# The last destination blocks of the pair stage: groups of 2, 1, 1, 1 blocks in place of 2, 2, 1

## The chip, the cores and the metric

The kernel runs on one core of a Trainium2 chip. The metric is the device time of one launch in microseconds, from the first to the last instruction of the core; lower is better. The engines are TensorE (PE), VectorE (DVE), ScalarE (ACT), GpSimd (POOL) and SyncE (SP). SP, ACT and POOL also issue DMA transfers, each into a queue of its own (q1 for SP, q10 for ACT, q0 for POOL), and all queues share the core's 16 DMA engines.

## The reference

Four graph layers run one after the other over 3125 nodes with 256 features and the same 50,000 edges (sorted by destination). The first is the one that the pair stage belongs to:

```python
h = jnp.maximum(_layernorm(x, axis=-1), 0.0)
msgs = edge_vals[:, None] * x[edge_col]                  # of layer 0, on h
agg = jax.ops.segment_sum(msgs, edge_row, num_segments=n)
h = (1.0 + eps[0]) * x + agg
h = _bn_relu(h @ W1 + b1, g1, be1)
h = _bn_relu(h @ W2 + b2, g2, be2)
...
x = x + ...                                              # the layer's result is added
```

Layers 1 and 2 sum weighted and unweighted neighbours of the same graph, and layer 3 is graph attention with four heads. In all of them the sum over edges is a product with a matrix of 3125 x 3125.

## The kernel before

The kernel turns the edge list into two dense matrices: for each destination and source the sum of the edge weights, and the number of edges. The 3125 nodes are 25 blocks of 125. At the start the tensor `pairs` in HBM (for each destination and source a weight and a count, both f32, interleaved) is filled with zeros, and POOL scatters the 50,000 merged edges into it, 125 at a time, in 100 rounds of four indirect DMAs (line 711). As the edges are sorted by destination, the blocks become complete one after the other; a block takes about four rounds. POOL counts `rounds_done`.

The **pair stage** reads `pairs` back while the scatter still runs. `SIZES` says how many destination blocks are read together, and each group is cut into five parts of 625 sources; a group and a part make a **unit**, in the order of `PUNITS`. The groups are numbered from 0: before, groups 0 to 4 have four blocks each, group 5 has blocks 20 and 21, group 6 blocks 22 and 23, and group 7 block 24. For each unit, in this order on every engine:

- SP loads the unit from `pairs` into R (line 496). The first unit of a group waits until the scatter has done the rounds that the group's last block needs (`rneed`, computed by DVE at lines 1625 to 1629). A unit of up to two blocks takes one of four slots of R, a larger one two, and a load waits until PE and DVE have finished with the slot.
- PE multiplies the features H with the unit's weights (line 894, and line 899 where a block meets its own sources; these matmuls are written `L894`, `L899`), in two chunks of 375 and 250 sources, and transposes weights and counts of each of the five source blocks into PSUM (line 914).
- DVE adds the products to the sum in Fb (line 1672), sums the counts (line 1683) and, in the last group alone, takes statistics (line 1652).
- ACT copies the transposed blocks from PSUM to two staging buffers, weights as f32 and counts as uint16 (lines 1338 and 1339), and after the first of the five blocks issues the stores of the unit before it, of weights to `wt_d` (line 1324) and of counts to `ct_d` (line 1327). A stored row of a source has 125 values for each block of the group, and each DMA has 640 such rows.

PE writes a transposed block only when ACT has emptied the PSUM buffer of two blocks earlier (`tr_ev`). After the last unit DVE finishes the statistics, ACT normalises, PE does the second product of layer 0 (line 797), and layers 1 and 2 read `wt_d` from line 536 on, when all stores have landed. A 1 MB load of W31 (line 521) is issued behind the last load of a unit.

Of the kernel before, what the change touches and what calls it, by code (L numbers as in the profile page):

```python
# [33 lines left out]
NMG = EC // MG  # L34
# [4 lines left out]
CHUNKS = [[(0, 4 * Q), (4 * Q, 4 * Q), (8 * Q, 4 * Q), (12 * Q, Q)], [(0, 4 * Q), (4 * Q, 4 * Q), (8 * Q, 4 * Q)]]  # L39
MGROUPS = [[(0, 4), (4, 4), (8, 4), (12, 1)], [(0, 4), (4, 4), (8, 4)]]  # L40
PAIRS_OF = [[(b, min(2, nj - b)) for b in range(0, nj, 2)] for j0, nj in HALF]
SIZES = [4, 4, 4, 4, 4, 2, 2, 1]
PG = [(sum(SIZES[:g]), SIZES[g]) for g in range(len(SIZES))]
PARTS = 5
PB = NB // PARTS
PW = PB * Q
LCHUNKS = [(0, 3 * Q), (3 * Q, 2 * Q)]
PUNITS = [(g, part) for g in range(len(SIZES)) for part in range(PARTS)]

# [69 lines left out]
def gnn_stack(nc, x, src, dst, edge_weight, eps0, W01, b01, g01, be01, W02, b02, g02, be02,  # L119
              W11, b11, W12, b12, Wl1, bl1, root_idx, W2, b2, W31, as31, ad31, b31, gnw, gnb, gnms,  # L120
              W32, as32, ad32, b32, out):
    with ExitStack() as ctx:
        sems = {}

        def S(name):
            if name not in sems:
                sems[name] = ctx.enter_context(nc.semaphore(name))
            return sems[name]

        def sb(name, shape, dt=F32):  # L130
            return ctx.enter_context(nc.sbuf_tensor(name, shape, dt))
# [19 lines left out]
        PT = sb("PT", [128, 4 * 4 * Q])  # L151
# [91 lines left out]
        S0 = 2816 + 4 * PW  # L243
        spans = B[:, S0:S0 + 4 * ECC]
        touch = B[:, S0 + 4 * ECC:S0 + 8 * ECC].rearrange("p (k t) -> p k t", k=4)
        landed = PT[:, 800:800 + NMG]
        rwait = B[:, S0 + 8 * ECC:S0 + 10 * ECC].rearrange("p (k t) -> p k t", k=2).bitcast(I32)
        CW = EA * Q
        src_i = Fb[0:ECC, 0:CW].bitcast(I32)
# [1241 lines left out]
        def _(dve):  # L1491
# [163 lines left out]
            for i, (g, part) in enumerate(PUNITS):  # L1655
# [9 lines left out]
                for c, (o, w) in enumerate(LCHUNKS):  # L1665
                    for k in range(KT):
# [6 lines left out]
                        else:  # L1673
                            cp(z, ps[:, n % 4, 0:w]).then_inc(S("l0_ev"), 1)
                        if g == len(SIZES) - 1:
                            if (part, c, k) != (0, 0, 0):
# [569 lines left out]
```

## Time and profile before

| what | us |
|---|---|
| median of 3 runs (lowest, highest) | 3699.06 (3691.95, 3702.07) |
| span of the profiled execution | 3699.5 |
| PE busy | 3370.1 (91%) |
| DVE busy | 2307.1 (62%) |
| ACT busy | 841.0 (23%) |
| POOL busy | 802.9 (22%) |
| stores on q10 | 52480 packets, 60.01 MB |

The profiled execution's span is also its time, and it stands 0.4 us above the median. Its pair stage runs from about 300 to 872 us; what follows it waits for it. Starts in the rows below are microseconds from the span's start. A queue's share in the DMA view is the time that its packets took, as a share of all 16 engines; shares of several queues can add up to a little more than 100%.

### The profile page before, as it was taken

What the parts mean: (1) busy time and instruction counts of PE and PEld (TensorE: products, weight loads), DVE (VectorE), ACT (ScalarE), POOL (GpSimd) and SP (SyncE); (2) the same over time, 40 slices, a digit from 0 to 9 for tenths busy, and PEclk for the clock granted to TensorE, in tenths of its full rate; (3) what the DMA queues carried; (4) which work ended last, traced back from release to release, by engine and by line L of the source; (5) the groups of instructions that cost most, each with busy time, mean ns of one, the idle gap of its engine ahead of it and who ended that gap; (6) DMA issues with size and microseconds to landing.
All of it is one profiled execution on the core that took longest, in us unless ns stands there. A gap on an engine that the chain in (4) does not pass through costs nothing. (4 is left out here: it accounts for less than half of the span.)

```text
span 3699.5 us, 34277 instructions
## 1 busy us (share of the span) xinstructions
PE 3370.1 (91%) x12633; PEld 1924.8 (52%) x12633; DVE 2307.1 (62%) x3045; ACT 841.0 (23%) x1111; POOL 802.9 (22%) x652
## 2 busy tenths in 40 slices
PE   6999867687999999999929999999999999997998
PEld 6897646464555455455524444444444444464444
DVE  9972322236111102343698888888888899968987
ACT  0103322234100000133112222222222223242222
POOL 3788888870000000000011111111111100010000
PEclk9999988898999999999959999999999999998999
DMA  9999978896343444321455555555555432284422
GB/s 354 366 278 237 283 169 242 219 256 144 126 132 125 132 136 132 111 80 53 123 169 142 131 128 123 135 118 130 135 119 132 111 97 67 60 295 145 123 63 68
DMA packets 279137, 572.59 MB, mean 155 GB/s; under 512 B 93394, under 2 KB 157672, under 8 KB 276922
## 3 DMA queue, kind: packets, MB, share of 16 engines
q1 hardware_dynamic: 140777, 432.89, 36.8%
q0 software_dynamic: 85712, 77.51, 13.3%
q10 hardware_dynamic: 52480, 60.01, 6.0%
q8 instruction: 100, 1.64, 0.2%
q14 instruction: 68, 0.55, 0.0%
HBM read 365.44 MB, written 204.87 MB: 154 GB/s over the span
## 5 line engine op out<-in xcount | busy, mean ns | idle before, releaser
L1202 PE MATMUL ps<-R,B 125*128 125x500 f32 x2800 | 1092.9, 541 | 33.3 <-DVE R L2118 27.3
L1202 PEld LDWEIGHTS ps<-R,B 125*128 125x128 f32 x2800 | 503.3, 190 | 595.7 <-issue 551.6
L711 POOL DMA_INDIRECT pairs<-w x400 | 618.7, 1547 | 195.3 <-issue 142.7
L1041 PE MATMUL ps<-R,H 125*128 125x500 f32 (+1 forms) x1400 | 543.4, 543 | 15.1 <-ACT H L1299 7.6
L1426 ACT ACTIVATE R<-R,asc 125x1625 f32<-125x1625 f32 (+1 forms) x200 | 320.2, 1601 | 989.1 <-DVE R L2105 989.1
L2105 DVE SCALAR_TENSOR_TENSOR R<-H,asc 125x1625 f32<-125x1625 f32 (+1 forms) x200 | 368.9, 1846 | 143.9 <-PE ps L1209 113.4
L2118 DVE SCALAR_TENSOR_TENSOR R<-R 125x1625 f32<-125x1625 f32 (+1 forms) x250 | 444.9, 1779 | 0.0
L1041 PEld LDWEIGHTS ps<-R,H 125*128 125x128 f32 x1400 | 253.5, 191 | 284.0 <-issue 281.0
L894 PE MATMUL ps<-R,H 125*128 125x375 f32 (+1 forms) x1000 | 304.4, 452 | 95.5 <-DMA R<-pairs 95.1
L1672 DVE TENSOR_TENSOR Fb<-Fb,ps 128x250 f32<-128x250 f32 (+1 forms) x140 | 67.2, 480 | 360.7 <-PE ps L894 278.0
L741 POOL DMA_DIRECT2D den_d<-R x138 | 119.2, 863 | 794.5 <-DVE R L2118 766.1
L1202 PE MATMUL ps<-R,H 125*128 125x500 f32 (+1 forms) x700 | 273.8, 547 | 19.1 <-DVE R L2118 17.3
L894 PEld LDWEIGHTS ps<-R,H 125*128 125x128 f32 x1000 | 187.3, 195 | 172.9 <-DMA R<-pairs 95.8
L1041 PE MATMUL ps<-R,B 125*128 125x500 f32 (+1 forms) x700 | 266.8, 538 | 1.6 <-ACT R L1383 0.9
L1913 DVE SCALAR_TENSOR_TENSOR Fb<-R,asc,Fb 125x1625 f32<-125x1625 uint16 (+1 forms) x144 | 265.1, 1841 | 0.0
L724 POOL DMA_DIRECT2D Fb<-ct_d x9 | 4.9, 545 | 987.6 <-PE ps L994 764.6
L1202 PEld LDWEIGHTS ps<-R,H 125*128 125x128 f32 x700 | 125.9, 192 | 160.3 <-issue 131.0
L1041 PEld LDWEIGHTS ps<-R,B 125*128 125x128 f32 x700 | 126.9, 190 | 140.6 <-issue 139.4
L914 PE MATMUL ps<-ident,R 125*125 125x125 f32 x1250 | 172.0, 286 | 27.8 <-ACT B L1339 18.4
L1562 DVE SCALAR_TENSOR_TENSOR R<-ps,Fb,R 125x500 bf16<-125x500 f32 (+3 forms) x400 | 190.9, 536 | 2.3 <-PE ps L838 2.3
L914 PEld LDWEIGHTS ps<-ident,R 125*125 125x125 f32 x1250 | 162.4, 197 | 48.2 <-ACT B L1339 23.2
L849 PE MATMUL ps<-Fb,R 125*125 125x4 bf16 x1000 | 128.3, 248 | 18.4 <-DVE R L1562 15.8
(316 smaller groups left out, 3039.6 us busy)
## 6 DMA issues: line engine op xcount, KB each, us to landing
pairs<-R SPq DMA_DIRECT2D x25, 3200.0 KB
R<-ct_d SPq DMA_DIRECT2D x162, 406.2 KB, 3.5
R<-pairs SPq DMA_DIRECT2D x25, 2500.0 KB
R<-ct_d SPq DMA_DIRECT2D x162, 375.0 KB, 3.2
R<-wt_d SPq DMA_DIRECT2D x50, 812.5 KB, 4.4
R<-wt_d SPq DMA_DIRECT2D x50, 750.0 KB, 4.2
den_d<-R POOLq DMA_DIRECT2D x75, 312.5 KB, 5.6
den_d<-R POOLq DMA_DIRECT2D x75, 250.0 KB, 4.8
```

The source lines that it names most:

```text
L711: pool.indirect_dma_start(pairs, bass.IndirectOffsetOnAxis(ap=key_u[:, c:c + 1], axis=0), val[:, c, :], None, compute_op=ALU.add)\
L741: pool.dma_start(den_d[a][k % 2], TT[q % TR][:, 8 * Q:w], accum_op=ALU.add).then_inc(S(f"den_sum{a}"), 16)
L849: last = mm(ps[0:Q, 4 + t % 2, c * 4:(c + 1) * 4], TW[c0][:, c * Q:(c + 1) * Q], vals[:, t * SC + c0, :], start=c0 == 0 and c == 0, stop=c ...
L894: last = mm(ps[:, n % 4, 0:w], H[0:Q, j0 + m, k * 128:(k + 1) * 128], pair_rows_at(i)[0:Q, m, o:o + w, 0], start=m == 0, stop=m == nb - 1 ...
L914: last = tr(ps[0:Q, 4 + 2 * (n % 2) + t, m * Q:(m + 1) * Q], pair_rows_at(i)[0:Q, m, b * Q:(b + 1) * Q, t], ident[0:Q, 0:Q])
L1041: last = mm(ps[:, bank, at:at + w], rows[0:Q, j, f * 128:(f + 1) * 128], TL[q % TS][0:Q, o:o + w], start=j == 0 and at == 0, stop=j == NB ...
L1202: last = mm(ps[:, bank, at:at + w], rows[0:Q, j, f * 128:(f + 1) * 128], TT[q % TR][0:Q, o:o + w], start=j == 0 and at == 0, stop=j == NB ...
L1426: a(t, t, ACT.Exp, bias=s2).then_inc(S("l3_exp"), 1)
L1562: stt(TW[c][:, b * CW + lo:(b + 1) * CW], ps[0:Q, (t % 2) * 2 + b, lo:CW], k, TRI[:, 0:CW - lo], ALU.is_equal, ALU.mult, accum_out=later[0 ...
L1913: stt(dst, t, score, dst, ALU.min, ALU.max).then_inc(S(name), 1)
L2105: stt(TT[q % TR][0:Q, 0:w], u[0:Q, 0:w], s8, u[0:Q, w:2 * w], ALU.add, ALU.max).then_inc(S("l3_a"), 1)
L2118: stt(t, t, 1.0, lc, ALU.min, ALU.mult).then_inc(S("l3_t"), 1)
```

## The change

The list of group sizes gets one more entry: blocks 22 and 23 form two groups of one instead of one group of two. Everything that is derived from the list follows (45 units instead of 40). As `rsel` then has nine rows of 100 instead of eight, the constant row `landed`, which lay behind them, moves within PT.

```diff
-SIZES = [4, 4, 4, 4, 4, 2, 2, 1]
+SIZES = [4, 4, 4, 4, 4, 2, 1, 1, 1]
 PG = [(sum(SIZES[:g]), SIZES[g]) for g in range(len(SIZES))]
...
-        landed = PT[:, 800:800 + NMG]
+        landed = PT[:, 1100:1100 + NMG]
```

On SP the difference is in the loads of blocks 22 and 23, the last but one group before (`R<-pairs` is a unit's load, `rneed` the number of rounds to wait for; in brackets the semaphores waited for):

```order
 L488 TENSOR_LOAD rneed
 L488 ISA x2
-L496 DMA R<-pairs 128x2x1250 [waits rounds_done,deg_done,tr_pe,l0_pe]
-L496 DMA R<-pairs 128x2x1250 [waits deg_done,tr_pe,l0_pe] x4
+L496 DMA R<-pairs 128x1250 [waits rounds_done,deg_done,tr_pe,l0_pe]
+L496 DMA R<-pairs 128x1250 [waits deg_done,tr_pe,l0_pe] x4
+L488 TENSOR_LOAD rneed
+L488 ISA x2
+L496 DMA R<-pairs 128x1250 [waits rounds_done,deg_done,tr_pe,l0_pe]
+L496 DMA R<-pairs 128x1250 [waits deg_done,tr_pe,l0_pe] x4
 L488 TENSOR_LOAD rneed
 L488 ISA x2
```

Five loads of two blocks have become ten of one, and each of the two blocks waits for its own rounds of the scatter, where both waited for those of block 23.

On ACT, among the copies of group 6, a unit's last and the next unit's first copies stood as follows before the change (R and PT, or B, are the staging buffers, and the two DMAs are the stores of the unit before):

```order
L1339 ACTIVATE B<-ps 125x250
L1338 ACTIVATE R<-ps 125x250 [waits tr_pe,planes_st0]
L1339 ACTIVATE PT<-ps 125x250
L1324 DMA wt_d<-B 128x5x250 [waits tr_ev]
L1327 DMA ct_d<-B 128x5x250
L1338 ACTIVATE R<-ps 125x250 [waits tr_pe]
```

At the same place in the program there now stands this:

```order
L1339 ACTIVATE B<-ps 125x125
L1338 ACTIVATE R<-ps 125x125 [waits tr_pe,planes_st0]
L1339 ACTIVATE PT<-ps 125x125
L1324 DMA wt_d<-B 128x5x125 [waits tr_ev]
L1327 DMA ct_d<-B 128x5x125
L1338 ACTIVATE R<-ps 125x125 [waits tr_pe]
```

Each store has as many rows as before (128 x 5), each half as long, and there are five more pairs of stores.

## Rows read from the trace of the kernel before

**Rows 1.** Busy time by stage: engines, granted clock (PEclk), DMA share, GB/s.
```profile
core 0: us, PE busy (x) PEld busy (x) DVE busy (x) ACT busy (x) POOL busy (x), PEclk, DMA share, GB/s
680.00:754.00 74.00, 72.15 (x374) 56.29 (x375) 23.74 (x29) 24.38 (x47) 61.81 (x41) 0.97 1.06 293
...
800.00:845.00 45.00, 38.51 (x185) 29.30 (x186) 16.73 (x27) 14.33 (x47) 15.16 (x10) 0.92 1.13 273
845.00:872.00 27.00, 21.17 (x100) 15.58 (x98) 19.32 (x45) 10.54 (x51) 0.00 (x0) 0.94 1.07 205
```

**Rows 2.** Order of time on PE, 680 to 926 us: start, length, idle before.
```profile
680.43 7.30 PE L894 MATMUL ps<-R,H 125*128 125x375 f32 x16 [43.32 <-DMA R<-pairs]
...
798.40 1.08 PE L914 MATMUL ps<-ident,R 125*125 125x125 f32 x8
800.61 2.91 PE L894 MATMUL ps<-R,H 125*128 125x375 f32 x8 [1.13 <-DMA R<-pairs]
...
811.50 2.04 PE L914 MATMUL ps<-ident,R 125*125 125x125 f32 x8 [3.95 <-ACT B L1339]
813.34 4.67 PE L894 MATMUL ps<-R,H 125*128 125x375 f32 x8
...
829.86 2.81 PE L894 MATMUL ps<-R,H 125*128 125x375 f32 x8
...
837.19 1.49 PE L894 MATMUL ps<-R,H 125*128 125x375 f32 x4
...
845.42 1.49 PE L894 MATMUL ps<-R,H 125*128 125x375 f32 x4
...
849.44 1.50 PE L894 MATMUL ps<-R,H 125*128 125x375 f32 x4
...
861.29 1.12 PE L914 MATMUL ps<-ident,R 125*125 125x125 f32 x4 [4.03 <-ACT B L1339]
...
871.55 0.63 PE L914 MATMUL ps<-ident,R 125*125 125x125 f32 x4
876.84 23.87 PE L797 MATMUL ps<-R,wA 128*128 128x500 f32 x56 [4.66 <-ACT R L1353]
...
925.93 4.31 PE L1041 MATMUL ps<-R,H 125*128 125x500 f32 x5 [7.58 <-ACT H L1299]
```

**Rows 3.** Issues of stores on ACT's queue: start, length.
```profile
804.81 5.95 ACTq L1327 DMA_DIRECT2D ct_d<-B  x1
...
826.35 0.55 ACTq L1327 DMA_DIRECT2D ct_d<-PT  x1
...
855.83 4.92 ACTq L1327 DMA_DIRECT2D ct_d<-PT  x1
```

**Rows 4.** Order of time on SP's queue, in four stretches.
```profile
794.80 5.11 SPq L496 DMA_DIRECT2D R<-pairs  x4
...
827.33 18.65 SPq L496 DMA_DIRECT2D R<-pairs  x4
...
850.04 0.89 SPq L521 DMA_DIRECT2D w<-in_L_gnn_W  x1
...
882.14 1.61 SPq L536 DMA_DIRECT2D R<-wt_d  x3
```

**Rows 5.** DMA view of 776 to 795 us: packets, MB, share.
```profile
q10 hardware_dynamic: 4043, 2.98, 75.3%
```

**Rows 6.** DMA view of 858 to 874 us.
```profile
q10 hardware_dynamic: 5344, 1.98, 95.5%
```

**Rows 7.** DMA view of 795 to 818 us.
```profile
q1 hardware_dynamic: 1088, 5.12, 60.5%
```

**Rows 8.** Waits from 800 to 872 us: in total, times, longest.
```profile
PE ps L914 <- ACT B L1339: 10.0, 7, 4.0
```

**Rows 9.** Order of time on POOL, the scatter's last issue.
```profile
816.35 1.54 POOL L711 DMA_INDIRECT pairs<-w  x1 [0.30 <-DMA pairs<-w]
```

## The prediction

> **What bounds the kernel now.** I read the busy time by stage first: the change touches only the pair stage, and what comes behind it starts when the stage ends. From 680 to 754 us PE is busy 72.15 of 74.00 us; from 800 to 845 only 38.51 of 45.00, and from 845 to 872 only 21.17 of 27.00. No other engine is near full there, while the DMA share stands at 1.06, 1.13 and 1.07 in all three [rows 1]. So PE bounds the groups of four, and something else, with full DMA engines, the end of the stage.
>
> The order of time on PE says what. At 680.43 it has waited 43.32 us for a load, that is, for the scatter. From then on it has a backlog and waits for a load only once: 1.13 us at 800.61, where blocks 22 and 23 begin [rows 2]. Block 24 begins at 845.42 with no wait, although the scatter's last indirect DMA is issued at 816.35 [rows 2, 9] and the first four loads of block 24 start at 827.33 [rows 4]. The last block is ready before PE is. The waits that cost are others: 3.95 us at 811.50 and 4.03 us at 861.29, both for ACT [rows 2], together 8 of the 10.0 us that PE waits there for that buffer [rows 8]. ACT was not computing then. Its issue of a store, 0.55 us at 826.35, took 5.95 us at 804.81 and 4.92 us at 855.83 [rows 3]. I read these two as a full store queue: the stores go out faster than the DMA engines carry them off, and ACT, PE's only way to empty PSUM of transposes, is held. After the first hold PE is also slower for a moment: 8 transposes take 2.04 us where 1.08 is usual, 8 matmuls 4.67 instead of 2.81 [rows 2]; the mean granted clock of that stretch is 0.92, so PE fell from 2.4 to 1.2 GHz behind the idle time [rows 1].
>
> **The change, part by part.** Five units of two blocks go, ten units of one come.
>
> *The wait for blocks 22 and 23 goes.* SP issues four loads at once from 794.80 us, when the scatter has passed block 23 [rows 4]. Block 22 alone is passed about four rounds earlier: 16 indirect DMAs of 1.54 us plus 0.30 us of idle time [rows 9], 29 us, so about 765 us. PE ends group 5 at 798.40 + 1.08 = 799.48 [rows 2] and goes on without the 1.13 us. Block 23 keeps its release near 795 us and is needed only after five units, so it is not waited for. Gain: 1.1 us.
>
> *PE's own work grows.* A clean two-block unit lasts 837.19 - 829.86 = 7.33 us; the one in which blocks 22 and 23 meet their own sources, 845.42 - 837.19 = 8.23. A one-block unit lasts 849.44 - 845.42 = 4.02 us [rows 2]. Ten of these with twice half of the extra 0.90 make 41.1 us, and five two-block units 37.55. Loss, if nothing held PE: 3.6 us. ACT's copies and DVE's adds keep their count per unit and so also double, but DVE is busy 19.32 of 27.00 us and ACT 10.54 even in group 7 [rows 1]; they stay beside PE. The ninth small row in `rneed` is one more DVE instruction on one partition, long before; nothing waits for it later than the scatter itself.
>
> *DMA work grows.* A unit's stores are as many packets as before, whatever the group's width. From 776 to 795 us the stores are of two-block units: 4043 packets in 75.3% of 16 engines over 19 us [rows 5], that is 0.753 x 19 x 16 / 4043 = 56.6 ns each. From 858 to 874 us nearly all are of one-block units: 0.955 x 16 x 16 / 5344 = 45.7 ns each [rows 6]. Half the bytes thus save only a fifth of the time. The kernel's 40 units have 52480 packets (profile table), 1312 each: 1312 x 56.6 / 16 = 4.64 us of all engines for a two-block unit, 3.75 for a one-block unit. Loads: 5.12 MB took 60.5% of 23 us [rows 7], 2.72 us per MB, so 3.48 us for 1.28 MB and 1.74 for 0.64. One two-block unit is 8.12 us of DMA, two one-block units 2 x (3.75 + 1.74) = 10.98. Five times the difference is 14.3 us, and at the share of about 1.1 that the queues reach together [rows 1] 13.0 us.
>
> On the same point the Trainium skill (DMA: Bandwidth & Descriptors, Specifications) asks for pieces of at least 512 bytes and says that smaller ones cost a read, a change and a write. Stored weights go from 1000 to 500 bytes here, so they fall below that line. By that rule a halved piece might be no cheaper at all, and the sum would be that of rival 3 below; the rows above show it cheaper by a fifth, and I keep theirs.
>
> *What of this is on the path.* Group 6 lasts from 799.48 to 845.42 us, 45.9 us [rows 2]. The three answers:
> - If the holds go away with the burst of loads and no new ones come, blocks 22 and 23 take 41.1 us, a gain of 4.8; block 24 takes 5 x 4.02 + 0.45 = 20.6 us instead of 872.18 - 845.42 = 26.8 [rows 2], a gain of 6.2. Together -11.0 us.
> - If every added microsecond of DMA work lies on the path, +13.0 us, less what the earlier loads of block 22 take out of the full stretch (at most three, 5.2 us).
> - If one-block units go at the pace that the five before have, 26.8 / 5 = 5.35 us each, the ten last 53.5 us: +7.6 us.
>
> I take the last, since it is measured on the same unit with its stores, loads and holds, and it is near the DMA work of a unit, 5.49 / 1.1 = 5.0 us. The 1 MB of W31 [rows 4], 2.8 us of DMA at the rate above, made that stretch slower and comes only once; on the other side three of its five loads were issued before it began (the fourth issue ends at 845.98) [rows 4], which made it faster by as much as 5 us of DMA. The two about cancel.
>
> *What comes behind.* The last stores land later by about as much as PE ends later. Line 536 starts at 882.14 us [rows 4], PE needs it at 925.93 us [rows 2]: over 40 us of cover, so this costs nothing. The rest of the kernel moves by the sum and keeps its length.
>
> **Sum.** 53.5 - 45.9 = +7.6 us on the path; the removed wait and the longer PE work are inside it. The profiled execution of before has 3699.5 us, 0.4 above the median, so 3699.06 + 7.6 = 3706.7, about 3707 us.
>
> **The rivals.**
> 1. *The holds go away (the other side).* The stall at 804.81 us comes ten microseconds after four loads that were released together [rows 3, 4]. With block 22 released 29 us earlier its loads follow one another as slots come free, and a store queue that never fills never holds ACT. For it: from 776 to 795 us q10 took only 75.3%, and no loads ran beside it [rows 5], so there was room. Against it: the second hold, at 855.83, comes without such a burst [rows 3], in the regime in which there would now be three times as many units. It decides if the one-block units run at 4.02 us: -11.0 us, 3688 us. With one hold of the two left, about 6 us with its slow clock, it is 3694.
> 2. *All DMA work is on the path and the queue stays full to the end.* +13 us, 3712 us; ACT's last stores are issued ahead of its first step for the normalisation, so a hold there would go to the path as well, 4 to 5 us [rows 3]: up to 3716.
> 3. *Store packets don't get cheaper when they get shorter*, in the mixture with loads: 56.6 ns for both sizes. Then two one-block units cost 2 x (4.64 + 1.74) = 12.76 us against 8.12, and five times 4.64 over 1.1 are +21 us: 3720 us. The shorter packets of the trace, in the same queue, speak against it [rows 6]. The rule of the Trainium skill above would do this here, if the added read ate the halved write.
> 4. *The change does nothing for the end*, because the scatter's last round sets it through block 24. Before, it does not: the first load of block 24 starts at 827.33 us and PE comes to it at 845.42 [rows 2, 4]; in the changed kernel it could only if PE came there 14 us earlier, which rival 1 at its best does not give (799.5 + 41.1 = 840.6). No chance.
>
> **How the numbers follow.** My forecast, one-block units between 4.7 and 5.6 us, gives +1 to +10 us: chance 0.60. Rival 1 with one hold left or none: 0.17, of which 0.04 is beyond -0.3% (11.1 us; a change of less than 0.3% is about what a measurement of this kernel can't tell from none). Rival 2: 0.18, and rival 3: 0.05; of the two some 0.18 is beyond +11.1 us. Faster 0.04, same 0.78, slower 0.18. The range of 3695 to 3714 leaves out the far halves of rivals 1 and 2 and rival 3, about 0.17 together; the forecast's own range is 3700 to 3709.
>
> **What would show it.** q10 has 45 x 1312 = 59040 packets. PE goes from block 21 to block 22 with no wait for a load, at about 799.5 us, and SP's first load of block 22 is issued before 790 us. The fifteen one-block units last about 80 us, PE's last transpose is at about 880 us instead of 872, and there are at least two issues of line 1327 of over 3 us among them. The last part of the stage, from PE's last transpose to line 797 and to the first product of line 1041, keeps its length to 1 us. Wrong would be: one-block units at 4.0 us without holds (rival 1), the last transpose beyond 885 us (rivals 2 and 3), or a difference that arises outside 680 to 930 us.

## The result and the profile after

The changed kernel takes 3705.38 us (median of 9 runs, 3702.72 to 3710.10), the kernel before 3698.70 us on the same chip (9 runs, 3691.95 to 3702.07). The medians are 6.7 us apart. The ratio of all the runs is 1.0024 [1.0015, 1.0032], which is 8.9 us, between 5.5 and 11.8. So the kernel is slower, by less than the 0.3% (11.1 us) that the prediction takes for none; only the end of the interval goes beyond it. The profiled execution of after is the fastest of its nine (3702.72 us, span 3701.0), that of before stands near its median; so the two spans differ by 1.5 us only, and what follows compares lengths inside the stage.

The table of queues on the page (packets, MB, share of 16 engines), and the busy time by stage, columns as in [rows 1]:

```profile
q10 hardware_dynamic: 59040, 60.01, 5.8%
```

```profile
680.00:754.00 74.00, 72.59 (x380) 56.63 (x379) 24.29 (x30) 26.01 (x50) 61.89 (x40) 0.98 1.03 288
754.00:795.00 41.00, 33.94 (x182) 26.62 (x181) 16.31 (x26) 14.23 (x47) 33.99 (x22) 1.00 1.16 273
795.00:850.00 55.00, 42.78 (x190) 29.92 (x189) 26.53 (x52) 20.16 (x100) 17.00 (x11) 0.94 1.14 205
850.00:875.00 25.00, 19.89 (x97) 14.23 (x95) 19.82 (x46) 10.51 (x54) 0.00 (x0) 1.00 1.10 215
```

The stage has the same limits as before: PE is busy 98% of the time with groups of four, 78% from 795 to 850 us (42.78 of 55.00), where the DMA share is 1.14. The bytes are the same, the packets of q10 are the 59040 that were worked out.

The order of time on PE, to be set beside [rows 2]; its rows of L894 are the first matmuls of group 4 and of blocks 22, 23 and 24:

```profile
677.25 7.91 PE L894 MATMUL ps<-R,H 125*128 125x375 f32 x16 [44.23 <-DMA R<-pairs]
...
794.09 1.08 PE L914 MATMUL ps<-ident,R 125*125 125x125 f32 x8
795.01 1.49 PE L894 MATMUL ps<-R,H 125*128 125x375 f32 x4
...
808.15 0.83 PE L914 MATMUL ps<-ident,R 125*125 125x125 f32 x4 [0.91 <-ACT PT L1339]
...
813.90 0.83 PE L914 MATMUL ps<-ident,R 125*125 125x125 f32 x4 [1.38 <-ACT B L1339]
...
821.09 0.83 PE L914 MATMUL ps<-ident,R 125*125 125x125 f32 x4 [2.38 <-ACT B L1339]
821.75 2.31 PE L894 MATMUL ps<-R,H 125*128 125x375 f32 x4
...
838.37 0.83 PE L914 MATMUL ps<-ident,R 125*125 125x125 f32 x4 [2.79 <-ACT B L1339]
...
850.08 1.50 PE L894 MATMUL ps<-R,H 125*128 125x375 f32 x4
...
864.58 0.83 PE L914 MATMUL ps<-ident,R 125*125 125x125 f32 x4 [2.52 <-ACT B L1339]
...
874.06 0.63 PE L914 MATMUL ps<-ident,R 125*125 125x125 f32 x4
879.34 23.37 PE L797 MATMUL ps<-R,wA 128*128 128x500 f32 x56 [4.66 <-ACT R L1353]
...
928.01 7.41 PE L1041 MATMUL ps<-R,H 125*128 125x500 f32 x16 [7.57 <-ACT H L1299]
```

At 795.01 there is no wait for a load any more. Blocks 22 and 23 last from 794.09 + 1.08 = 795.17 to 850.08, 54.9 us, where they had 45.9 [rows 2]: 9.0 us more. Block 24 ends at 874.06 + 0.63 = 874.69, 24.6 us after 26.8: 2.2 us less. Together 79.5 us against 72.7. The difference of 6.8 us lies between 5.5 and 11.8; that it is so near the difference of the medians is partly luck, as each length is of one execution. The end itself is only 2.5 us later than before, since this execution came to block 22 4.3 us earlier: the scatter let PE begin group 4 at 677.25 instead of 680.43 [rows 2], and group 5 was 1.7 us shorter. Ahead of block 22 only the ninth row of `rsel` is changed and, from 770 us, the place of block 22's loads, and the medians leave no room for such a gain. I take it for a matter of the two executions: in e1 and e2 below, group 4 begins at 676.57 and 679.58. It is why the span hides most of the loss.

The issues of stores on ACT's queue (start, length), those of [rows 3] among them, then the order of time on SP's queue, in four stretches (blocks 22 to 24 are the fifteen loads from 770.62 us):

```profile
805.81 1.80 ACTq L1327 DMA_DIRECT2D ct_d<-PT  x1
...
811.65 1.70 ACTq L1327 DMA_DIRECT2D ct_d<-PT  x1
...
816.88 1.84 ACTq L1324 DMA_DIRECT2D wt_d<-B  x1
818.75 1.79 ACTq L1327 DMA_DIRECT2D ct_d<-B  x1
...
834.14 3.69 ACTq L1327 DMA_DIRECT2D ct_d<-PT  x1
...
842.51 1.92 ACTq L1327 DMA_DIRECT2D ct_d<-B  x1
...
860.23 2.96 ACTq L1324 DMA_DIRECT2D wt_d<-B  x1
```

```profile
770.62 0.33 SPq L496 DMA_DIRECT2D R<-pairs  x1
...
779.68 0.33 SPq L496 DMA_DIRECT2D R<-pairs  x1
...
832.12 22.54 SPq L496 DMA_DIRECT2D R<-pairs  x5
854.71 0.45 SPq L521 DMA_DIRECT2D w<-in_L_gnn_W  x1
```

The loads of block 22 start 24 us earlier than in [rows 4]. The two long holds of before have become many shorter ones: from 800 us on, nine issues of a store take over 1 us, where before has two. The waits view of PE, 795 to 875 us (in total, times, longest), has 12.7 us for the buffer that had 10.0 in [rows 8], in 12 pieces, and the longest is 2.8 instead of 4.0. The second fence is of before, 800 to 872 us, for the other buffer.

```profile
PE ps L914 <- ACT B L1339: 12.7, 12, 2.8
PE ps L914 <- ACT PT L1339: 4.3, 11, 0.9
```

```profile
PE ps L914 <- ACT PT L1339: 1.7, 5, 0.4
```

So PE waits 17.0 us for ACT, where it waited 11.7 and another 1.1 for a load. That is some 4 of the 6.8 us; the rest is PE's own time, which the prediction put at 3.6 us more.

### The profile page after: what moved, and what is told of

Same layout as the page of the kernel before. It is cut to its first block, busy times and chain, and to the rows that moved or that the text cites. A ratio compares the mean times of both kernels' runs of the same rounds, so it can differ in the third digit from the quotient of the medians.

```text
span 3701.0 us, 34407 instructions
## 1 busy us (share of the span) xinstructions
PE 3367.1 (91%) x12633; PEld 1920.7 (52%) x12633; DVE 2317.7 (63%) x3071; ACT 845.5 (23%) x1161; POOL 802.9 (22%) x652
## 3 DMA queue, kind: packets, MB, share of 16 engines
q10 hardware_dynamic: 59040, 60.01, 5.8%
## 4 chain that ended last, share of the span: by engine, by line
PE 41%; DVE 7%; issue 4%; DMA 1%; ACT 1%; POOL 0%; DVEq 0%; ACTq 0%; POOLq 0%
PE ps L1202 28%; PE ps L1041 3%; PE ps L1166 2%; PE ps L1230 2%; PE ps L1209 2%; DVE R L2118 2%; DVE wB L2081 1%; DVE PT L1913 1%; DVE wA L1913 1%; PE ps L994 1%; DMA den_d<-R 1%; DVE Fb L1913 0%; PE ps L1232 0%; DVE PT L2081 0%; PE ps L1142 0%
## 5 line engine op out<-in xcount | busy, mean ns | idle before, releaser
L1041 PE MATMUL ps<-R,H 125*128 125x500 f32 (+1 forms) x1400 | 543.1, 543 | 15.1 <-ACT H L1299 7.6
L1041 PEld LDWEIGHTS ps<-R,H 125*128 125x128 f32 x1400 | 253.6, 191 | 283.7 <-issue 280.7
L894 PE MATMUL ps<-R,H 125*128 125x375 f32 (+1 forms) x1000 | 303.3, 449 | 94.1 <-DMA R<-pairs 93.6
L1672 DVE TENSOR_TENSOR Fb<-Fb,ps 128x375 f32<-128x375 f32 (+1 forms) x160 | 76.8, 480 | 355.4 <-PE ps L894 295.8
L894 PEld LDWEIGHTS ps<-R,H 125*128 125x128 f32 x1000 | 184.6, 193 | 168.3 <-DMA R<-pairs 94.2
L1041 PE MATMUL ps<-R,B 125*128 125x500 f32 (+1 forms) x700 | 266.8, 538 | 1.6 <-ACT R L1383 0.9
L914 PE MATMUL ps<-ident,R 125*125 125x125 f32 x1250 | 174.9, 286 | 31.0 <-ACT B L1339 20.7
L1041 PEld LDWEIGHTS ps<-R,B 125*128 125x128 f32 x700 | 127.1, 190 | 140.4 <-issue 139.2
L914 PEld LDWEIGHTS ps<-ident,R 125*125 125x125 f32 x1250 | 162.7, 196 | 57.4 <-ACT B L1339 27.7
```

The lines of the kernel that those rows point to most:

```text
L894: last = mm(ps[:, n % 4, 0:w], H[0:Q, j0 + m, k * 128:(k + 1) * 128], pair_rows_at(i)[0:Q, m, o:o + w, 0], start=m == 0, stop=m == nb - 1 ...
L914: last = tr(ps[0:Q, 4 + 2 * (n % 2) + t, m * Q:(m + 1) * Q], pair_rows_at(i)[0:Q, m, b * Q:(b + 1) * Q, t], ident[0:Q, 0:Q])
L1041: last = mm(ps[:, bank, at:at + w], rows[0:Q, j, f * 128:(f + 1) * 128], TL[q % TS][0:Q, o:o + w], start=j == 0 and at == 0, stop=j == NB ...
```

## The experiments

"Blocks 22 to 24" is the time on PE from the end of block 21's last transposes to the stage's last transpose, in the profile; ratios are to the kernel before on the same chip. The kernels with stores to another place (e3, e4, e7 to e10) leave other values in the columns of the blocks concerned of the two stored matrices; those columns are filled once during group 3, and their profiles reach block 22 some 3 to 9 us later than the kernel that they change, so lengths are compared, not ends. No run has this filling beside after's own stores. A length is of one execution each. The edits are shortened: what signals the end of a store, where rows of constants move, and the making of the new tensors are left out.

| kernel | ratio | blocks 22 to 24, us | length |
|---|---|---|---|
| before | 1 | 799.5 to 872.2 | 72.7 |
| after | 1.0024 [1.0015, 1.0032] | 795.2 to 874.7 | 79.5 |
| e1 | 1.0068 [1.0054, 1.0082] | 808.6 to 888.0 | 79.3 |
| e2 | 1.0043 [1.0029, 1.0057] | 795.9 to 881.3 | 85.4 |
| e3 | 0.9996 [0.9987, 1.0005] | 800.7 to 863.7 | 63.0 |
| e4 | 1.0002 [0.9993, 1.0011] | 802.3 to 867.9 | 65.5 |
| e7 | 1.0006 [0.9997, 1.0015] | 803.7 to 872.2 | 68.6 |
| e8 | 1.0009 [1.0000, 1.0018] | 803.3 to 872.1 | 68.9 |
| e9 | 1.0008 [0.9999, 1.0017] | 803.3 to 873.0 | 69.7 |
| e10 | 1.0029 [1.0018, 1.0039] | 803.3 to 877.3 | 74.0 |

**e1: blocks 20 and 21 split too.**

```diff
-SIZES = [4, 4, 4, 4, 4, 2, 1, 1, 1]
+SIZES = [4, 4, 4, 4, 4, 1, 1, 1, 1, 1]
```

> Blocks 20 and 21 are split as well, so the last five blocks are single (sizes 4,4,4,4,4,1,1,1,1,1). Theory (store packets fill the queue and hold ACT): another 10 units at some 5.3 us instead of 43 us for blocks 20 and 21, about +8 to +10 us on the changed kernel, 3714 us, with more issues of line 1327 above 1 us. Rival 1 (only PE's fixed work per unit counts, 0.7 us for each two-block unit that is split): +3.6 us, 3709 us, and no new holds.

Blocks 22 to 24 last what they last in after. Blocks 20 and 21 take 57.9 us (750.7 to 808.6) instead of 43.3 (751.9 to 795.2 in after): 14.6 us more, or 5.8 us for a single unit. The ratios agree as far as they go: 1.0068 - 1.0024 of 3699 us are 16.3 us, with some 6 us to either side. The direction was the theory's, its size too small. The waits of PE for ACT from 750 to 888 us, in total, times and longest, say that PE waits for the same two buffers, now all along the five blocks:

```profile
PE ps L914 <- ACT B L1339: 14.3, 19, 3.1
PE ps L914 <- ACT PT L1339: 14.0, 17, 2.9
```

One hold of ACT is of another kind: from 762.7 to 767.7 us it waits 5.0 us until a store of counts has landed and its staging buffer is free. Before and after have two such waits each, of 3 to 5 us, in group 5.

**e2: block 22 released late.** As after, but block 22 waits for block 23's rounds, as it did before the change.

```diff
-PG[g][0] + PG[g][1] - 0.5, tnum[0:1, :]
+PG[g][0] + PG[g][1] - 0.5 + (g == 6), tnum[0:1, :]
```

> The changed kernel, but block 22 waits for the rounds of block 23, so the early release is taken back while the split stays. Theory: the early release is worth the wait for the first load, about 5 us at 795 us (four loads of half the size in a burst), of which the later units give some back; 3707 to 3711 us. Rival (the early release saves nothing, since the DMA work stays the same): 3705 us, as the changed kernel.

The stage waits for the scatter again, and the order of time on PE shows it at block 22's first matmul:

```profile
794.80 1.08 PE L914 MATMUL ps<-ident,R 125*125 125x125 f32 x8
800.68 2.87 PE L894 MATMUL ps<-R,H 125*128 125x375 f32 x4 [4.80 <-DMA R<-pairs]
```

Blocks 22 to 24 last 85.4 us: 85.4 - 72.7 = 12.7 us more than before, and 85.4 - 79.5 = 5.9 more than after. The 12.7 can't all be put down to the split. This execution reached block 22 at 795.9 us, before's at 799.5, and both began it when the loads had come, at 800.7 and 800.6; so e2 waits 4.80 us where before waited 1.13, and 3.7 of the 12.7 us are this. From the first matmul on, e2 lasts 80.6 us, before 71.6 and after 79.7. So the split with the late release costs 9.0 us besides the wait, and of the 5.9 us that the early release gives back, all but about 1 are the wait, which would have been shorter had PE come later. The time, 3712.9 us, lies above the 3707 to 3711 that were expected; the ratio puts e2 15.9 us above before.

**e3: stores of the same bytes in few pieces.** Blocks 22 and 23 store each unit as 128 rows of 2500 and 1250 bytes into a tensor of their own, where there were 640 of 500 and 250.

```diff
+if g in PACKED:                      # groups 6 and 7
+    act.dma_start(scrw[i], w_[:, 0:n_])
+    act.dma_start(scrc[i], c_[:, 0:n_])
+    return
```

> The changed kernel; the units of blocks 22 and 23 store the same number of bytes from the same staging buffers, but as one piece per partition (128 packets of 2500 or 1250 bytes in a DMA instead of 640 of 500 or 250) to a place of its own in HBM; their columns of the two matrices hold other values, stored in the quiet time of group 3. Theory (packets of the stores are what holds ACT): these ten units run at 4.0 to 4.2 us, 41 to 43 us instead of 53, and block 24 begins with an empty queue; 10 to 14 us less than the changed kernel, 3693 us. Rival (fixed work per unit, or the bytes): 3705 us.

The three blocks take 21.0 us each, 63.0 in all: 16.5 less than in after. In the order of time on PE these are block 21's last transposes and the stage's:

```profile
799.64 1.08 PE L919 MATMUL ps<-ident,R 125*125 125x125 f32 x8
...
863.10 0.63 PE L919 MATMUL ps<-ident,R 125*125 125x125 f32 x4
```

No issue of a store takes over 1.5 us from 795 us on, block 24's with their usual pieces included, and PE's waits for ACT from 800 to 864 us are short:

```profile
PE ps L919 <- ACT B L1357: 3.1, 7, 0.9
PE ps L919 <- ACT PT L1357: 3.0, 8, 0.5
```

(L919 and L1357 are L914 and L1339 here.) A single unit takes 21.0 / 5 = 4.2 us, near the 4.02 that the prediction read from [rows 2] for one without holds. The loads are the same, so the holds come from the stores. The edit changes their number of pieces and their place at once, though, and brings the filling in group 3; e7 to e10 take the first two apart. The median, 3695.6 us, is 1.4 below before's, and the ratio can't tell the two.

**e4: the kernel before, with group 6's stores in few pieces.** The edit of e3 with `PACKED = (6,)` on before's sizes.

> The kernel before; the five units of group 6 (blocks 22 and 23 together) store the same bytes in 128 packets per DMA instead of 640, elsewhere in HBM, as in the other packed run. Theory: the hold near 805 us comes from the stores of group 5 behind the burst of loads and may stay in part, the rest of group 6 runs at 7.33 us; group 7 begins with less in the queue: 3 to 8 us less than before, 3693 us. With the packed run of single blocks it tells what the split costs without its packets: PE's 3.6 us less the 1.1 us of the wait, so the two packed runs should differ by 0 to 4 us. Rival (fixed work per unit): 3699 us.

Blocks 22 to 24 last 65.5 us, 7.2 less than before and 2.5 more than e3: with cheap stores the split is no loss, and rather a gain. The medians of e3 and e4, on one chip, are 3695.6 and 3698.4 us. That e4 would be 3 to 8 us faster than before did not come true in its time (1.0002). The hold that opens group 6 stays, in the order of time on ACT:

```profile
806.05 6.33 ACTq L1343 DMA_DIRECT2D ct_d<-B  x1
```

So that hold, 5.95 us in [rows 3], is not made by group 6's own stores: what is issued there is the store of group 5's last unit, behind those of its other units, while the burst of loads begins.

**e5, e6, e11: smaller groups earlier**, so that PE has less of a backlog.

```diff
-SIZES = [4, 4, 4, 4, 4, 2, 1, 1, 1]
+SIZES = [4, 4, 4, 4, 2, 2, 2, 2, 1]       # e5
+SIZES = [4, 4, 4, 4, 2, 2, 2, 1, 1, 1]    # e6
+SIZES = [4, 4, 4, 4, 3, 2, 2, 1, 1]       # e11
```

> Sizes 4,4,4,4,2,2,2,2,1: the group of four before the last groups is split into two of two, and blocks 22 and 23 stay together. Blocks 16 and 17 can then be worked on in the 43 us in which PE waits for the scatter at 680 us, so PE has no backlog when it comes to block 22. But blocks 22 and 23 are released near 795 us as before. Theory (with no backlog the release of the last groups sets the end): PE waits for them from about 775 to 800 us, the burst and its hold stay, the end of the stage stays near 872 us: 3697 us, -4 to +3 us on before. Rival (PE's backlog is the end, so work moved ahead of 680 us comes off it): -30 us, 3667 us.

> Sizes 4,4,4,4,2,2,2,1,1,1: the split of the change on top of the earlier split. Theory: block 22 is released near 765 us and now finds PE free near 775 us; 28 us for each of blocks 22 and 23 and 25 for block 24, with the store queue as full as in the changed kernel, end the stage at 855 to 860 us instead of 872: 3680 to 3687 us, and the early release, worth nothing before, pays for the packets. Rival (store packets alone set the end, wherever the units lie): 3705 us or more, since there are five more units of stores.

> Sizes 4,4,4,4,3,2,2,1,1: the backlog at 680 us is cut by a group of three, and only the last two blocks are single, so there are 45 units of stores like in the changed kernel, ten of them of single blocks instead of fifteen. Theory (a group's split pays where PE would wait for its release, and costs its unaligned short pieces where PE has a backlog): blocks 21 and 22 end near 810 us, block 23 near 835, block 24 near 860, 10 us before the kernel before; 3686 to 3693 us. Rival (the scatter's last round and block 24's five units set the end, so all such splits end alike): as the run of sizes 4,4,4,4,2,2,2,1,1,1, 3 us below before.

Medians against before on the same chip: 3695.10 to 3696.24 (ratio 0.9994 [0.9985, 1.0003]), 3693.43 to 3696.24 (0.9994 [0.9985, 1.0003]) and 3693.03 to 3699.81 (0.9985 [0.9976, 0.9994]). e11 is faster than both kernels, by 5.5 us (2.2 to 8.9) against before by its ratio; e5 and e6 can't be told from before, and the interval of e11 overlaps with theirs, so its lead over them, and with it its theory against the rival, is not shown. e6 stayed above the 3680 to 3687 us that were expected; e5's time is as expected, but its stage did not end near 872 us. In the profiles the stage ends at 859.5, 862.1 and 862.9 us, where before has 872.2. The order of time on PE says how: PE now waits for releases, in e5 for 13 and for 18 us, in e6 for 14 us and at blocks 22 and 23 too, in e11 earlier and less:

```profile
733.70 5.37 PE L894 MATMUL ps<-R,H 125*128 125x375 f32 x8 [13.48 <-DMA R<-pairs]
...
792.86 5.11 PE L894 MATMUL ps<-R,H 125*128 125x375 f32 x8 [18.34 <-DMA R<-pairs]
```

```profile
735.53 5.04 PE L894 MATMUL ps<-R,H 125*128 125x375 f32 x8 [14.43 <-DMA R<-pairs]
...
807.13 2.87 PE L894 MATMUL ps<-R,H 125*128 125x375 f32 x4 [5.97 <-DMA R<-pairs]
...
836.61 2.87 PE L894 MATMUL ps<-R,H 125*128 125x375 f32 x4 [4.40 <-DMA R<-pairs]
```

```profile
645.44 6.33 PE L894 MATMUL ps<-R,H 125*128 125x375 f32 x12 [11.89 <-DMA R<-pairs]
...
767.24 5.37 PE L894 MATMUL ps<-R,H 125*128 125x375 f32 x8 [7.49 <-DMA R<-pairs]
...
867.56 23.34 PE L797 MATMUL ps<-R,wA 128*128 128x500 f32 x56 [4.69 <-ACT R L1353]
```

The first two rows are of e5, the next three of e6, the last three of e11. In e5 the loads of blocks 22 and 23 come in a burst too, and there is no hold behind it (units of 7.33 us, the clean length of [rows 2]): PE had waited 18 us for the release, and the stores had that time to land. That burst and standing stores are both needed fits e4 and e5, but no run changes the stores alone ahead of the same burst. In e11 line 797 starts 9.3 us earlier than in [rows 2] (867.56 against 876.84).

**e7 to e10: what in the pieces costs.** All four have after's groups and after's 640 pieces for a DMA; as in e3, blocks 22 and 23 are stored to another place, and this place differs.

```diff
+if g in PACKED:                                         # groups 6 and 7
+    act.dma_start(scrw[i][:, :, 0:125], wst[:, :, 0:125])     # e7; e8: 0:128
+    act.dma_start(scrc[i][:, :, 0:Q], cst[:, :, 0:Q])
+    return
```

The places are (128, PB, 256) in e7 and e8 (pieces 1024 bytes apart for weights of 500 or 512 bytes, 512 apart for counts of 250), (PB, 128, 3136) in e9 (12544 and 6272 apart), and (128, PB, 250) in e10 (1000 and 500 apart).

> As the packed run of single blocks, with the same fill in group 3 and the same place of its own in HBM, but each store in 640 pieces of 500 or 250 bytes again. It tells packets from place and from the fill. Theory (packets): from the end of group 4 to the stage's end as long as in the changed kernel, 123 us instead of the 105 us of the packed run; with the fill's shift of 4 to 7 us 3709 to 3714 us. Rival (the scattered rows of the two matrices cost, not the number of pieces): 105 us there, 3695 us.

> The run before with pieces of 512 bytes for the weights in place of 500 (three columns of the staging buffer more); the counts stay at 250 bytes. Theory (time per packet, whatever its size): no difference, within 3 us of the run with 500 bytes. Rival (pieces below 512 bytes cost an extra read): if half of a unit's packets lose a penalty that is worth noticing, 1 us or more for each of the ten units, 10 us less, near 3700 us.

> The run with pieces of 500 and 250 bytes needed 68.6 us for blocks 22 to 24 where the changed kernel needs 79.5, with as many packets; its pieces lie 1024 or 512 bytes apart and begin at multiples of these. Here the same pieces lie as far apart as in the two matrices (rows of 12544 and 6272 bytes, the blocks of 128 rows one behind the other), but each begins at a multiple of 64 bytes. If the distance is what costs: 77 to 80 us for blocks 22 to 24, total 3708 to 3714 us. If it is where a piece begins: 68 to 70 us, total 3699 to 3704 us.

> The same pieces close together, 1000 and 500 bytes apart, so that most begin at no multiple of 64 bytes, as in the matrices. If the distance is what costs: 68 to 70 us for blocks 22 to 24, total 3699 to 3704 us. If it is where a piece begins: 77 to 80 us, total 3708 to 3714 us.

By lengths in the table: 500 or 512 bytes for the weights is one (68.6 and 68.9 us), and so is the distance (68.6 near, 69.7 far). Where a piece starts is not: e10, in which most pieces start at no multiple of 64 bytes from the tensor's beginning, lasts 4 to 5 us longer than e7 and e9, in which all do. The times say so too: 3706.97 us in e10 and 3699.54 in e9 on one chip, and their ratios' intervals do not meet. So e7's theory, that only the number of packets counts, is wrong: with as many as after, it lasts 68.6 us and not 79.5. e10, with 74.0, lies between the two lengths that were named for it. The lengths of e9 and e10 run between these rows on PE (two of e9, two of e10):

```profile
802.19 1.08 PE L919 MATMUL ps<-ident,R 125*125 125x125 f32 x8
...
872.37 0.63 PE L919 MATMUL ps<-ident,R 125*125 125x125 f32 x4
```

```profile
802.21 1.08 PE L919 MATMUL ps<-ident,R 125*125 125x125 f32 x8
...
876.69 0.63 PE L919 MATMUL ps<-ident,R 125*125 125x125 f32 x4
```

The DMA view of 812 to 850 us (packets, MB, share of 16 engines), of after (stores and loads), then the stores of e9 and e10:

```profile
q10 hardware_dynamic: 9122, 3.30, 58.0%
q1 hardware_dynamic: 951, 4.25, 50.5%
```

```profile
q10 hardware_dynamic: 11818, 4.34, 47.0%
```

```profile
q10 hardware_dynamic: 10089, 3.73, 61.4%
```

Share x 38 us x 16 / packets is 38.7 ns for a packet in after, 24.2 in e9 and 37.0 in e10. Of the 16.5 us between after and e3, 5.6 to 6.7 go with the number of pieces (e7 and e9 against e3; the ratios can't tell these), 4 to 5 with their starts (e10 against them), and 5.5 us, between e10 and after, stay open: after writes the two matrices, with rows of 12500 and 6250 bytes, and e10 tensors of its own; and e10 has the filling and comes to block 22 8 us later. So the pieces are shown to cost 11.0 us of the 16.5.

## Why the prediction was right

**What bounds the stage.** Right: PE comes to the last blocks with a backlog, and the removed wait (1.13 us) is all that the scatter had cost there in that execution; in one that comes as early as e2 the wait is 4.8. What holds PE is ACT in its issue of a store, and what holds ACT is the stores: with those of e3 the holds and 16.5 us go, 11.0 of them by the pieces alone (e10 against e3).

**The term that carried the sum**, ten single units at 5.35 us, was 53.5 and measured 54.9. The rest of the fifteen units was taken unchanged at 26.8 and measured 24.6; its longest issue of a store is 2.96 us, where it was 4.92 [rows 3]. The errors of 1.4 and 2.2 us offset each other in part, so the fifteen units lasted 79.5 us where about 80.3 were predicted, and +7.6 us became +6.7 in the medians and +8.9 by the ratio. That the errors offset each other is luck.

**The pace was right; the reason given for it is not shown.** The prediction took it from block 24 and set the W31 load against three early issues; no run tests that. The second of its three answers, the added DMA work of 13.0 us less "at most 5.2" for the earlier loads, gives +7.8, as good a size. e1 and e2 come near its parts: the split without early release costs 9.0 us for blocks 22 and 23 besides the wait, 12.7 with it (14.6 for blocks 20 and 21), and the early release gives back 5.9, mostly that wait. Which sum is the mechanism can't be told from these. In e1 a single unit takes 5.8 us in blocks 20 and 21 and not 5.35, so the pace is no constant; taking it for one made that expectation too low.

**The prices of the DMA work** were taken for constants, and they are none. In after, 812 to 850 us, a packet of the stores took 38.7 ns and not 45.7, and a MB of loads 0.505 x 38 / 4.25 = 4.5 us and not 2.72. And the stretch of [rows 5], taken to have room since q10 used 75.3% and no loads ran, had the scatter in it, with a share that fills the rest:

```profile
q0 software_dynamic: 1951, 0.01, 31.6%
```

**The rivals.** The first, that the holds go away, is what cheap stores would give: e3 measures 63.0 us where 41.1 + 20.6 = 61.7 were worked out. Its ground, that the burst of loads makes the hold, is at most half the cause: e5 has the burst without the hold, and after has holds without the burst. The second rival, +13 us, is near what e2 lasts longer with the early release taken back, 12.7 us, but 3.7 of these are a wait for the scatter. The third, that packets get no cheaper when they get shorter, would have given +21 us; e1 and e2 last 12.7 to 14.6 longer. The fourth, that the scatter sets the end, did not happen.

**What it said would show.** The packets, the missing wait, SP's first load before 790 us and the fifteen units came as said, and the last part of the stage kept its length (4.65 us from the last transpose to line 797 in both; 53.3 us to line 1041 after 53.75). Wrong were the two issues of line 1327 over 3 us: there is one, of 3.69, and one of line 1324 of 2.96. The holds are more and shorter; it is the sum of PE's waits that grew. The last transpose came at 874.7 instead of 880 us, because that execution reached block 22 4.3 us earlier.

**The rule of 512 bytes** (the Trainium skill, DMA: Bandwidth & Descriptors, Specifications), which the prediction set behind the rows, is not borne out here for stores: e7 and e8 differ in that line alone, for the weights (the counts have 250 bytes in both), and by 0.3 us. The Trainium skill, on the same page (How a descriptor splits into AXI transactions), says of reads that a transfer which doesn't begin at a multiple of 256 bytes pays for the bytes ahead of it. Of stores no run shows a threshold, but e10 against e7 and e9 agrees with it in direction, by 4 to 5 us.

**Open.** The 5.5 us between e10 and after; PE's waits for ACT are 2.7 of them (17.0 us against 14.3). And why e5 and e6, whose stage ends 10 to 13 us earlier in the profile, are not faster than before by more than 1 to 3 us in the medians: e6's profiled execution is the fastest of its eleven runs (3688.70 against a median of 3693.43), and in e5's the kernel behind the first L1041 takes 2780.3 us instead of 2773.6. What makes this part differ from one execution to another was not tried.

## What to carry to other kernels

A finer cut at the end of a pipeline helps where the consumer waits for the producer. Here it waited 1.1 us, or 4.8 in an execution that came earlier (e2), and an earlier release could win little more than that. Of the kernels that cut earlier, where the backlog arises, e11 is 2 to 9 us faster than before. When a cut divides the rows of a store, count the pieces and look where each begins, not only at the bytes: here halving the rows cost 9 to 15 us for five units, and the same bytes in whole rows, elsewhere, nothing. A price read from a unit in the regime that the change spreads can be better than a sum of parts, but find out by one run each what helped and what hurt that unit, before taking the pace for a constant.

## What was not expected of the hardware

A store of 640 pieces can hold the issuing engine: 0.55 us is an issue when the queue is free [rows 3], 6.33 us in e4 at the end of group 5. The time of a packet of 250 or 500 bytes goes with where it begins (37.0 ns against 24.2 in the queue's share, e10 and e9). In the length of the three blocks, neither the distance to the next piece (68.6 and 69.7 us) nor the step from 500 to 512 bytes (68.6 and 68.9) shows.
